# Row maxima of two softmax attentions: one reduction over 1024 keys in two PSUM banks, and another order of the score tiles

**Profiler page.** One profiled execution on the slowest core, in us unless ns is written; L12 is line 12 of the kernel. 1 busy time (PEld: TensorE's weight loads), 2 busy tenths in 40 slices (PEclk: granted clock), 3 DMA queues, 4 the chain that ended last, 5 costly groups with the idle time before them and its releaser, 6 DMA issues.

```text
span 622.0 us, 6777 instructions; the slowest of 8 cores (607.7 to 622.0 us)
## 1 busy us (share of the span) xinstructions
PE 552.4 (89%) x2448; PEld 297.1 (48%) x2448; DVE 433.1 (70%) x737; ACT 266.3 (43%) x452; POOL 158.1 (25%) x135
## 2 busy tenths in 40 slices
PE   3799999999999799989988796788987669899996
PEld 3455444444444344444465464564744454444432
DVE  3478999998898977743179999951396478755402
ACT  1211666666656366657602232213382042244452
POOL 3600012221161550030024269424011553000000
PEclk9998999999999799999998797979999776688887
DMA  7652402030202040031000000000001305330000
GB/s 213 186 101 48 141 1 52 2 52 1 52 2 51 1 103 17 1 127 62 1 0 1 0 1 1 0 1 1 1 0 58 77 2 135 93 77 1 1 25 9
DMA packets 16001, 26.39 MB, mean 42 GB/s; under 512 B 7872, under 2 KB 11232, under 8 KB 15584
## 3 DMA queue, kind: packets, MB, share of 16 engines
q1 hardware_dynamic: 15536, 25.86, 16.5%
q0 software_dynamic: 432, 0.10, 0.2%
HBM read 13.38 MB, written 1.57 MB: 24 GB/s over the span
## 4 chain that ended last, share of the span: by engine, by line
PE 64%; DVE 26%; issue 3%; DMA 3%; ACT 1%; POOL 1%; SPq 0%; POOLq 0%; DVEq 0%
PE psB L516 21%; PE psA L516 21%; PE psO L516 18%; DVE maxes L994 3%; DVE q_t L381 2%; DVE q_e L377 2%; DVE maxes_e L1282 2%; DVE q_e L376 2%; DVE mid L383 1%; DVE mid_max L370 1%; DMA wmod<-in_wmod 1%; DVE max_joined L1005 1%; DVE xn L1153 1%; DMA yT<-u_scratch 1%; DVE sp_l L1217 1%
## 5 line engine op out<-in xcount | busy, mean ns | idle before, releaser
L994 DVE TENSOR_REDUCE maxes<-psA 128x1 f32<-128x512 f32 x256 | 162.1, 679 | 26.8 <-PE psA L516 25.9
L837 ACT ACTIVATE probs<-psB 128x512 f32<-128x512 f32 x236 | 137.2, 597 | 91.5 <-PE psB L516 85.8
L516 PE MATMUL psA<-k_slot,q_slot 96*128 96x512 f32 x256 | 114.1, 468 | 4.6 <-DVE maxes L994 3.9
L516 PE MATMUL psB<-q_slot,k_slot 97*128 97x512 f32 x236 | 106.3, 457 | 0.6 <-ACT probs L837 0.5
L516 PEld LDWEIGHTS psA<-k_slot,q_slot 96*128 96x128 f32 x256 | 48.7, 195 | 49.6 <-DVE maxes L994 42.1
L516 PE MATMUL psO<-probs,v_mem 128*17 128x512 f32 x512 | 68.2, 605 | 0.3 <-ACT probs L837 0.3
L516 PEld LDWEIGHTS psB<-q_slot,k_slot 97*128 97x128 f32 x236 | 45.8, 196 | 19.0 <-ACT probs L837 16.1
L1282 DVE TENSOR_REDUCE maxes_e<-psA 128x1 f32<-128x512 f32 x64 | 40.1, 681 | 20.9 <-PE psA L516 20.9
L932 ACT ACTIVATE probs_e<-psB 128x512 f32<-128x512 f32 x56 | 31.3, 597 | 51.9 <-PE psB L516 51.9
L516 PE MATMUL psO<-probs_e,v_e 128*64 128x512 f32 x128 | 41.1, 728 | 0.0
L699 POOL TENSOR_TENSOR rden_wide<-rden,ones 128x512 f32<-128x512 f32 x8 | 8.4, 1048 | 116.7 <-DVE rden L1034 116.7
(11 more groups left out here) (278 smaller groups left out, 873.7 us busy)
## 6 DMA issues: line engine op xcount, KB each, us to landing
w_late<-in_w_late SPq DMA_DIRECT2D x1, 2816.0 KB, 10.0
k_slot<-split_kH SPq DMA_DIRECT2D x32, 64.0 KB, 2.3
q_slot<-split_qH SPq DMA_DIRECT2D x32, 64.0 KB, 2.3
k_e_slot<-split_e_kH SPq DMA_DIRECT2D x16, 128.0 KB, 2.3
wmod<-in_wmod SPq DMA_DIRECT2D x1, 1536.0 KB, 17.4
x<-in_x SPq DMA_DIRECT2D x4, 256.0 KB, 6.0
wmod<-in_wmod SPq DMA_DIRECT2D x1, 1024.0 KB, 13.9
k_slot<-split_kL SPq DMA_DIRECT2D x16, 64.0 KB, 2.3
```

Of the source, the lines that this page charges most:

```text
L516: return nc.tensor.matmul(o, l, r, start=first, stop=last, **kw)
L837: exp_done.on(act.activation(probs[group % 2][:, j, :], pair_bank(u)[1], ACT.Exp))
L994: ins = dve.reduce_max(maxes[:, p % 2, r:r + 1], item_bank(k), AX.X)
```

**Timings so far.**

- time, median of 3 runs: 618.95 us (613.99 to 619.08)
- span of the profiled execution, slowest core: 622.0 us (cores: 607.7 to 622.0)
- TensorE busy (matmul): 552.4 us, 89%
- VectorE busy: 433.1 us, 70%
- ScalarE busy: 266.3 us, 43%
- reductions of L0 (line 994): 256, 162.1 us
- reductions of the expert part (line 1282): 64, 40.1 us
- chain that ended last: TensorE 64%, VectorE 26%

**Task.**

```python
def _L0_attn_ref(x, Wq, bq, Wk, bk, Wv, bv, Wo, bo, attn_scale):   # x 4 x 1024 x 256, 16 heads of 16
    q, k, v = ...                                                    # x @ W.T + b, by head
    scores = jnp.einsum('bhqd,bhkd->bhqk', q, k) * attn_scale[0]
    same_block = idx[:, None] // CHUNK == idx[None, :] // CHUNK      # CHUNK = 64
    mask = (idx[None, :] > idx[:, None]) & same_block
    scores = jnp.where(mask[None, None], -jnp.inf, scores)
    w = jax.nn.softmax(scores, axis=-1)
    out = jnp.einsum('bhqk,bhkd->bhqd', w, v)
    return out.transpose(0, 2, 1, 3).reshape(Bsz, Tlen, C) @ Wo.T + bo

def _L1_ffn_ref(...):          # 8 heads of 32; expert e projects its 256 tokens from the first 256 / 2**e features
    attn = jnp.einsum('bhqd,bhkd->bhqk', q, k) * scale
    attn = jax.nn.softmax(attn, axis=-1)
    attn_out = jnp.einsum('bhqk,bhkd->bhqd', attn, v)
    ...

x = x + ga * _L0_attn_ref(modulated layernorm of x)
x = x + gb * _L0_ffn_ref(...)      # blockwise FP4 quantized gate, up, down
x = x + ga * _L1_attn_ref(...)     # attention without softmax
x = x + gb * _L1_ffn_ref(...)
```

**Modification.** A tile of the maximum pass is now 128 queries by 1024 keys in both banks of one psA tensor. TensorE still fills it in two halves, but signals once, behind the second; VectorE takes it with one reduction. The join of halves is gone, and the transposition that makes the row reads the maxima directly. The ring is two tiles of two banks: the first half of a tile waits until the tile two places before it has been taken, and the transposition is a tile of its own in this ring. In L0 the maximum pass goes by query tile, then head, then half (it went by head, query tile, half), and the second pass by key tile, head, half (it went by key tile, half, head). The lead of the expert part goes from 9 to 10, and the place of the transposition from 5 (3 in the expert part) to 4 halves into the next pair. The expert part's code is changed in the same manner as the L0 code shown here.

```diff
@@ -69,31 +69,43 @@
     SLOTS = 3
     MAX_ROW = 96
     STEPS = 2 * 2 * NT
-    MAXES = 2 * NT * 2
-    ITEMS = MAXES + 1
-    RING = 4
+    HALVES = 2 * NT * 2
     START = 6
     LEAD = 14
-    TURN_DELAY = 5
+    TURN_DELAY = 4
     Q_PARTS, K_PARTS = "HHL", "HLH"
 
+    def key(self, pair, i):
+
+        if i < self.HALVES:
+            return pair * self.HALVES + i
+        return (pair + 1) * self.HALVES + (self.TURN_DELAY if pair else 0) - 0.5
+
     def stream(self):
 
-        late = lambda p, i: (p, i + self.TURN_DELAY + 0.5) if p and i == self.MAXES else (p, i)
-        return sorted(((p, i) for p in range(self.PAIRS) for i in range(self.ITEMS)), key=lambda pi: late(*pi)[0] * self.MAXES + late(*pi)[1])
-
-    def items_by(self, pair, step):
+        return sorted(((p, i) for p in range(self.PAIRS) for i in range(self.HALVES + 1)), key=lambda pi: self.key(*pi))
+
+    def maxes_of(self, stream):
+
+        taken, at = -1, []
+        for _, i in stream:
+            taken += i % 2 == 0
+            at.append(taken)
+        return at
+
+    def halves_by(self, pair, step):
 
         lead = self.START + (self.LEAD - self.START) * (step + 1) // self.STEPS if pair == 0 else self.LEAD
-        return min(self.ITEMS * self.PAIRS, self.ITEMS * (pair + 1) + lead + self.ITEMS * (step + 1) // self.STEPS)
-
-    def max_of(self, item):
-
-        return item // (2 * NT), item % (2 * NT) // 2, item % 2
+        upto = self.HALVES * (pair + 1) + lead + step + 1
+        return sum(self.key(p, i) < upto for p in range(self.PAIRS) for i in range(self.HALVES + 1))
+
+    def max_of(self, i):
+
+        return i // 2 % 2, i // 4, i % 2
 
     def head_of(self, step):
 
-        return step // QUAD, step % QUAD // 2, step % 2
+        return step // QUAD, step % 2, step % QUAD // 2
 
     def group_of(self, pair, half, side):
 
@@ -107,22 +119,22 @@
     PAIRS_OF_TILE = P // HDE // 2
     MAX_ROW = 3 * HDE
     STEPS = 2 * NT
-    MAXES = 2 * NE * 2
-    ITEMS = MAXES + 1
-    RING = 4
+    HALVES = 2 * NE * 2
     START = 6
-    LEAD = 9
-    TURN_DELAY = 3
+    LEAD = 10
+    TURN_DELAY = 4
     PROBS = 4
     SIDE = 64
     Q_PARTS, K_PARTS = "HHL", "HLH"
 
+    key = Pairs.key
     stream = Pairs.stream
-    items_by = Pairs.items_by
-
-    def max_of(self, item):
-
-        return item // (2 * NE), item % (2 * NE) // 2, item % 2
+    maxes_of = Pairs.maxes_of
+    halves_by = Pairs.halves_by
+
+    def max_of(self, i):
+
+        return i // (2 * NE), i % (2 * NE) // 2, i % 2
 
     def head(self, pair, side):
 
...
@@ -207,8 +219,7 @@
         q_inv = {n: sb_in(r0, f"w_inv_{n}", [P, w // BLOCK]) for n, w in nat_cols.items()}
         probs = [sb_in(r0, f"probs{s}", [P, QUAD, HALF]) for s in range(2)]
         osum = sb_in(r0, "osum", [P, HALF])
-        maxes = sb_in(r0, "maxes", [P, 2, Pairs.MAXES])
-        max_joined = sb_in(r0, "max_joined", [P, 2 * NT])
+        maxes = sb_in(r0, "maxes", [P, 2, 2 * NT])
         max_row = [sb_in(r0, f"max_row{s}", [2 * NT, P], F32R) for s in range(2)]
         rden = sb_in(r0, "rden", [P, HALF // P * QUAD])
         rden_wide = sb_in(r0, "rden_wide", [P, HALF])
...
@@ -444,9 +456,9 @@
                 return psA["qk".index(name)][:, half_cols(half)]
             return psO[:, half_cols(half)] if name == "q" else psB[half][:, :]
 
-        def item_bank(k):
-
-            return psA[k % s0.RING // 2][:, half_cols(k % 2)]
+        def max_banks(n):
+
+            return psA[n % 2]
 
         FOUR_BANKS = (s0.PAIRS - 2) * s0.STEPS + 26
 
@@ -462,7 +474,7 @@
         W_CUTS = 4
         W_SCALE_STEPS = {1: (2, 6, 10, 16, 24, 28), 2: (2, 6, 10, 16, 24, 28)}
         W_POWER_STEPS = {3: (2, 6, 10, 16, 24, 28), 4: (2, 6, 10, 16, 24, 28)}
-        FIRST_ITEMS = (4, 7, 10, 13, 16, 20, 24, 28, 32)
+        FIRST_HALVES = (4, 6, 10, 12, 16, 20, 24, 28, 32)
 
         MODROW_BANKS = [psO[:, 0:HALF], psO[:, HALF:T], psB[1][:, :], psB[0][:, :]]
 
...
@@ -984,25 +993,21 @@
 
                 taken = [0]
 
-                def take_items(upto):
-
-                    while taken[0] < upto:
-                        k = taken[0]
-                        p, r = STREAM[k]
-                        dve.wait_ge(max_ps.sem, max_ps.at(k + 1))
-                        if r < s0.MAXES:
-                            ins = dve.reduce_max(maxes[:, p % 2, r:r + 1], item_bank(k), AX.X)
+                def take_maxes(upto):
+
+                    while taken[0] < len(STREAM) and (last := max(k for k, n in enumerate(MAX_AT) if n == MAX_AT[taken[0]])) < upto:
+                        p, i = STREAM[last]
+                        n = MAX_AT[last]
+                        dve.wait_ge(max_ps.sem, max_ps.at(n + 1))
+                        if i < s0.HALVES:
+                            side, t, _ = s0.max_of(i)
+                            ins = dve.reduce_max(maxes[:, p % 2, side * NT + t:side * NT + t + 1], max_banks(n)[:, :], AX.X)
                         else:
                             if p >= 2:
                                 dve.wait_ge(row_in.sem, row_in.at(p - 1))
-                            ins = dve.tensor_scalar(max_row[p % 2][:], item_bank(k)[0:2 * NT, 0:P], -1.0, None, ALU.mult)
+                            ins = dve.tensor_scalar(max_row[p % 2][:], max_banks(n)[0:2 * NT, 0:P], -1.0, None, ALU.mult)
                         max_taken.on(ins)
-                        taken[0] += 1
-                        if r == s0.MAXES - 1:
-
-                            dve.wait_ge(max_taken.sem, max_taken.at(k + 1))
-                            m = maxes[:, p % 2, :].rearrange("p (c h) -> p c h", h=2)
-                            joined.on(dve.tensor_tensor(max_joined[:, :], m[:, :, 0], m[:, :, 1], ALU.max))
+                        taken[0] = last + 1
 
                 CLAMP_PARTS = 9
 
...
@@ -1423,28 +1424,29 @@
 
                 issued = [0]
 
-                def issue_items(upto):
+                def issue_halves(upto):
 
                     while issued[0] < upto:
                         k = issued[0]
-                        p, r = STREAM[k]
-                        if k >= s0.RING:
-                            pe.wait_ge(max_taken.sem, max_taken.at(k - s0.RING + 1))
-                        if r == s0.MAXES:
-                            pe.wait_ge(joined.sem, joined.at(p + 1))
-                            ins = pe.transpose(item_bank(k)[0:2 * NT, 0:P], max_joined[:, :], ident[:])
+                        p, i = STREAM[k]
+                        n = MAX_AT[k]
+                        if n >= 2 and i % 2 == 0:
+                            pe.wait_ge(max_taken.sem, max_taken.at(n - 1))
+                        if i == s0.HALVES:
+                            pe.wait_ge(max_taken.sem, max_taken.at(MAX_AT[STREAM.index((p, s0.HALVES - 1))] + 1))
+                            max_ps.on(pe.transpose(max_banks(n)[0:2 * NT, 0:P], maxes[:, p % 2, :], ident[:]))
                         else:
-                            side, t, half = s0.max_of(r)
+                            side, t, half = s0.max_of(i)
                             if t == 0 and half == 0:
                                 pe.wait_ge(pair_in[p][side].sem, pair_in[p][side].at(PAIR_DMAS))
                             slot = p % s0.SLOTS
                             here = t // (NT // 2) == half
-                            ins = mm(item_bank(k), q_slot[slot][0:s0.MAX_ROW, side, t * P:(t + 1) * P],
+                            ins = mm(max_banks(n)[:, half_cols(half)], q_slot[slot][0:s0.MAX_ROW, side, t * P:(t + 1) * P],
                                      k_slot[slot][0:s0.MAX_ROW, side, half_cols(half)], True, not here)
                             if here:
-                                c = t * P - half * HALF
-                                ins = mm(item_bank(k)[:, c:c + P], ident_b[:], mask_qk[:], False, True)
-                        max_ps.on(ins)
+                                ins = mm(max_banks(n)[:, t * P:(t + 1) * P], ident_b[:], mask_qk[:], False, True)
+                            if half:
+                                max_ps.on(ins)
                         issued[0] += 1
 
 
...
```

More of the change, by code:

```diff
@@ L269, in build @@
         attn_e = [sb_in(r3, f"attn_e{f}", [P, own]) for f in range(NF)]
-        maxes_e = sb_in(r3, "maxes_e", [P, 2, ExpertPairs.MAXES])
-        max_joined_e = sb_in(r3, "max_joined_e", [P, 2 * NE])
+        maxes_e = sb_in(r3, "maxes_e", [P, 2, 2 * NE])
         max_row_e = [sb_in(r3, f"max_row_e{s}", [2 * NE, P], F32R) for s in range(2)]
@@ L319, in build @@
         STREAM = s0.stream()
+        MAX_AT = s0.maxes_of(STREAM)
         proj_ps, high, low = sig("proj_ps"), sig("high"), sig("low")
@@ L323, in build @@
         pair_in = [[sig(f"pair_in{p}_{side}", 16) for side in range(2)] for p in range(s0.PAIRS)]
-        max_ps, max_taken, joined, row_in = sig("max_ps"), sig("max_taken"), sig("joined"), sig("row_in", 16)
+        max_ps, max_taken, row_in = sig("max_ps"), sig("max_taken"), sig("row_in", 16)
```

(58 more changed lines are left out.)

10 lines of the change are left out of this document (4 added, 6 removed).

**Effect.** Slower: a run takes 3.4% more time than it did.

The changed kernel takes 640.8 us (median of 4 runs, 636.6 to 652.4) where the kernel before takes 618.6 us (median of 4): the ratio is 1.0345 with a 95% interval of 1.028 to 1.041. It is slower by 21 to 22 us. The profiled execution lasted 652.4 us because its cores 6 and 7 ran at a lower granted clock than the others, in 650 us each, so single stretches are read on cores 0, 1 and 5, which span 636.7, 632.3 and 629.3 us.

What follows compares the result with a forecast made beforehand. TensorE was taken to bound L0 attention, VectorE only from about 171 to 220 us, where weight rounding is added. The sum 618.95 - 5.5 + 6 + 2.5 + 2 was given as about 623 us, range 609 to 631 us.

Steps and rivals of the forecast that it cites:

- the tile behind the transposition waits about 0.9 us, 6 us over seven pairs: L0 and expert steps: transposition uses a ring place, so TensorE waits a reduction less one score tile; 6 us in L0.
- TensorE waits about 2 us at the start: L0's start: the second tile needs the other head, whose last query part is issued at 36.36 us; about 2 us lost.
- 4 to 5 us are won where VectorE bounds, and about 1 us in the run-ups: VectorE-bound L0 stretch and both attentions' run-ups: joined reductions and no join save 4 to 5 us plus about 1 us.
- 2.5 us over three expert pairs: Expert attention: TensorE's waits for a whole reduction, less one score tile, behind transpositions add 2.5 us over three pairs.
- the order by head first leaves the score and value products' work as it was: Score and value products: no matmul is removed and the new order leaves their work unchanged; no time added or saved.
- The rival to the other side: Queued TensorE work covers transposition waits, VectorE's relief ends 171 to 220 us stalls and lower clock; about 611 us, chance 0.22.

**Why the prediction was wrong.**

The forecast was 623 us, within 1% of before, with a range of 609 to 631 us; the kernel took 640.8 us. Its terms as written (618.95 - 5.5 + 6 + 2.5 + 2) add to 624.0 us and not to 623, which changes nothing here. The direction of the sum was right, its size was not: the added waits were found but priced without the clock that falls behind many of them, and the expected gain did not come.

**Main cause.** The change adds waits of TensorE in stretches that TensorE bounds, and behind many of them the granted clock falls to half for some microseconds. At the start of L0, TensorE waits 3.3 to 4.0 us for the other head's operands, and the first row of maxima is written 7.7 us later than before (71.7 against 64.0 us, median of the cores). Behind each transposition it waits about 1.2 us for a whole reduction of 1024 keys, and the five pairs between the writing of the second and of the seventh row take 166.8 us in place of 156.1. In this stretch, on a core of median length, TensorE is idle for 10.2 us in place of 4.0 and busy 4.6 us longer with the same work, at a mean granted clock of 0.95 in place of 0.98. With both placed as before (the maximum pass by head first, the transposition in a step of its own) the kernel took 625.1 us, ratio 1.014, and the end of L0 came 12.7 of the 18.3 lost microseconds earlier. The other 5.6 us of L0 and the 4.0 us of the expert part are not undone by these two.

**The step "the tile behind the transposition waits about 0.9 us, 6 us over seven pairs".** The mechanism was right, the term was mis-sized. The wait itself measured 0.7 to 1.5 us. But around one transposition on core 1, two groups of four steps that take 3.63 us each where nothing disturbs them took 5.74 and 4.82 us: 3.3 us more with a wait of 1.21 us. About 0.3 us of it is the place of the transposition itself, the rest slower matmuls: the eight value products right behind the wait ran in 1.91 us in place of 1.05. The granted clock of the following 4 us was 0.64, with 0.50 (1.2 GHz) as the lower of its two levels. The clock fell behind 18 of 24 such waits of 1.2 to 1.5 us, those behind the third to fifth transposition on each core, and not behind the other six. With three unused matmuls put into each wait, waits of 0.5 to 0.8 us were left, none of them was followed by a fall, and the five pairs took 162.2 us against 166.8 us, 4.6 us less although work was added. The Trainium skill, "TensorE: Matmul & The Clock Gate", in its part on the HAM clock gate, says that the array's clock is gated by how busy TensorE has been recently, at half rate or at full rate. The trace agrees, with 0.50 and 1.00 as the levels in the rows. The prediction itself noted a clock of 0.91 in a stretch where TensorE stood, and then priced every new wait at its bare length.

**The step "TensorE waits about 2 us at the start".** The mechanism was right and the term too small. The wait was 3.57 us on core 1, since the operand landed about 1.8 us after the end of its 1.53 us of issuing. Behind it the clock stood at 0.50 for 4 us, so that four projection matmuls took 3.62 us in place of 1.88. This fall adds to the loss on three of the eight cores, where the first row came 34.8 to 36.8 us behind the core's first score tile; on the other five, at 31.8 to 32.4 us (before 26.1 to 27.9), the kernel before has a fall of the same length a little later. The order of the maximum pass alone, in an otherwise unchanged kernel, moved the first row by 5.9 us and the end of L0 by 5.7 us.

**The step "4 to 5 us are won where VectorE bounds, and about 1 us in the run-ups".** This failed. The reduction came out as estimated: two of 1024 keys take 2.34 us together, 1.17 each, against 1.20 for two of 512, so it saves 0.03 us per tile, and VectorE's busy time in L0's windows fell by 3 to 6 us in 40. But what bounds in the rounding stretch is a single VectorE instruction that stands still, not VectorE's sum of work. A rounding step over 352 elements took 3.49 us where the other three of its kind took 0.34; it began 0.16 us behind a GpSimd instruction of 3.44 us and ended 0.2 us behind it. The next tile's banks come free only behind it: TensorE waited 3.12 us there, where it had waited 2.65 us before. With the two main parts put back, L0 was still 5.6 us longer than before, so no net gain arrived; there a second wait of 2.69 us, behind a rounding step of 2.85 us beside a GpSimd instruction of 2.81 us, was new. The Trainium skill, "SBUF — State Buffer", section "SBUF: two separate sides", says that VectorE and GpSimd share one pair of ports, which a GpSimd operation, or a VectorE operation in a two-port mode or (against a GpSimd operation that reads SBUF) with two SBUF inputs, holds as an exclusive lock for its whole length while the other waits. The trace agrees with its 3.49 us; neither kernel removes that wait. The removed join (0.17 us alone, up to 2.36 us) was long only beside GpSimd instructions, and in the five pairs TensorE never waited for it. In the run-ups nothing was won either: with the maximum pass by head first again, the first row of L0 came 28.3 us behind the first score tile on the median core, where it took 27.7 us before.

**The step "2.5 us over three expert pairs".** About right. Behind the three transpositions TensorE waits 0.89, 1.21 and 0.98 us for maxima on core 0 where it waited 0.36 us once, and the stretch from the first reduction to the end is 4.0 us longer. Here is the second of them (core 0, changed kernel):

```profile
572.38 0.50 PE L525 MATMUL psA<-k_e_slot,q_e_slot 96*128 96x512 f32 x1 [1.21 <-DVE maxes_e L1288]
```

In the run-up of this part two more waits, of 0.85 and 1.41 us, stand where the kernel before waited 1.89 us for the join. All these waits together are 5.3 us in place of 2.3, so they are 3 of the 4.0 us; the last microsecond stays open. Giving the transposition its own step did not shorten this part (96.3 against 95.3 us).

**The step "the order by head first leaves the score and value products' work as it was".** Nothing speaks against it: the other order of the second pass's score tiles alone, in one execution, gave 615.5 us against 616.5 us, and 155.9 against 156.1 us for the five pairs.

**The rival to the other side**, relief of VectorE with the waits covered, for 611 us: relief came, but the waits were not covered. The tile that waits is the next in TensorE's program, and on core 1 the value products behind it in the program ran from 132.37 us, after the wait that ended at 131.15 us.

**What to carry to other kernels.**

Merging two short operations into one here halved the number of places in the ring as well as the number of instructions; count what the coarser place costs at the one step where something else (here a transposition) takes a place, before counting the saved fixed costs, which were 0.03 us per tile here. Where TensorE is the bound, price new waits at what the rows behind such waits show: over the five pairs 6.2 us more of idle time went with a loss of 10.7 us. Then look for a place where queued work covers them: one step of delay for the tile behind the transposition brought back 7.2 us, although it brought a new wait of 2.7 us elsewhere. An order that alternates between two operand sets asks for both at the start; check when the second one lands.

**What the runs showed of the hardware.**

A wait as short as 1.21 us, with no idle time of TensorE above 0.2 us in the 30 us ahead of it, was followed by a granted clock of 0.64 over the next 4 us, and one of 3.57 us by 0.50. Six of 24 waits of 1.2 to 1.5 us were followed by no fall at all. Waits of 0.50 us in the same places, with matmuls added ahead of them, were followed by 1.00. Keeping TensorE at work with matmuls that nobody reads made five pairs 4.6 us shorter. The reduction from two PSUM banks in one instruction takes 1.22 us by itself (1.17 back to back) for 1024 elements, against 0.68 us (0.60 back to back) for 512. A VectorE rounding step over 352 elements took 0.34 us alone and 3.49 us when it began just behind a GpSimd instruction of 3.44 us.
